# A graph layer's edge pipeline: TensorE adds source rows and attributes while it transposes them, ahead of the held rows and the counts

## The diff under test

VectorE's sum is gone, and the buffer `e_sum` is now `attr` and is not written by VectorE. TensorE multiplies the attributes of 128 edges with the identity and adds the product of the source rows with the identity to it in the same PSUM accumulation: two products in place of each transpose. These stand ahead of the held transposes and the counts in TensorE's order, and directly wait for the DMAs. The rings of source rows and attributes are freed by `turned` (the products are done) and not by the sum. ScalarE takes the exponential of `below` ahead of that of `drop`. The counting and pairing at the last steps are moved to fit.

```diff
@@ SyncE, GpSimd
-            sp.wait_ge(e_summed, NI)
+            sp.wait_ge(turned, NI)
...
-                wait(pool, e_summed, j - RE + 1)
+                wait(pool, turned, j - RE + 1)
@@ VectorE
-                if s and s.known and s.j == NI - 1:
-                    find_pair_rows()
                 r = slot.step(-1)
...
+                n = slot.step(1)
+                if n and n.known and n.j == NI - 1:
+                    count_up_to()
+                if q:
                     first_hold = q.known and q.j == 0
                     wait(dve, turned_back, q.j - 1)
...
-                n = slot.step(1)
                 if n and n.known and n.j == NI - 1:
-                    count_up_to()
                     find_block_starts()
-                if n:
-                    dve.wait_ge(gathered[n.slot], 128 * n.turn + 128)
-                    dve.wait_ge(attr_here[n.slot], 32 * n.turn + (48 if n.known and n.j == NI - 1 else 32))
-                    v.tensor_tensor(e_sum[:, n.slot], e_sum[:, n.slot], x_src[:, n.slot], ALU.add).then_inc(e_summed, 1)
+                if s and s.known and s.j == NI - 1:
+                    find_pair_rows()
@@ TensorE
                     pe.wait_ge(divided, q.j + 1)
                     for k in range(G):
                         t.transpose(back_ps[:, 1, k * P:(k + 1) * P], quot[:, now(q.slot)][:, k * P:(k + 1) * P], ident[:, :])
+                s = slot.step(1)
...
+                if s:
+                    wait(pe, weighed, s.j - 1)
+                    pe.wait_ge(attr_here[s.slot], 32 * s.turn + (48 if s.known and s.j == NI - 1 else 32))
+                    pe.wait_ge(gathered[s.slot], 128 * s.turn + 128)
+                    for k in range(G):
+                        t.matmul(msg_ps[:, s.slot % 2, k * P:(k + 1) * P], attr[:, s.slot, k].rearrange("p h c -> p (h c)"),
+                                 ident[:, :], start=True, stop=False)
+                        ins = t.matmul(msg_ps[:, s.slot % 2, k * P:(k + 1) * P], x_src[:, s.slot, k].rearrange("p h c -> p (h c)"),
+                                       ident[:, :], start=False, stop=True)
+                    ins.then_inc(turned, 1)
+                if q:
                     pe.wait_ge(held, q.j + 1)
...
                     ins.then_inc(counted, 1)
-                s = slot.step(1)
...
-                if s:
-                    pe.wait_ge(e_summed, s.j + 1)
-                    wait(pe, weighed, s.j - 1)
-                    for k in range(G):
-                        ins = t.transpose(msg_ps[:, s.slot % 2, k * P:(k + 1) * P],
-                                          e_sum[:, s.slot, k].rearrange("p h c -> p (h c)"), ident[:, :])
-                    ins.then_inc(turned, 1)
@@ ScalarE
-                    act.wait_ge(drop_made, s.j + 1)
-                    a.activation(c_ps[:, s.slot % 2, :], drop_ps[:, s.slot % 2, :], ACT.Exp).then_inc(c_made, 1)
                     act.wait_ge(below_made, s.j + 1)
                     wait(act, a_made, s.j - 1)
                     a.activation(e_exp[:, s.slot % 2, :], below[:, s.slot % 2, :], ACT.Exp).then_inc(e_made, 1)
+                    act.wait_ge(drop_made, s.j + 1)
+                    a.activation(c_ps[:, s.slot % 2, :], drop_ps[:, s.slot % 2, :], ACT.Exp).then_inc(c_made, 1)
```

More of the change, by code:

```diff
@@ L173, in gnn_resnorm @@
         x_src = sb("x_src", [P, RE, G, 2, C])
-        e_sum = sb("e_sum", [P, RE, G, 2, C])
+        attr = sb("attr", [P, RE, G, 2, C])
         same_bc = sb("same_bc", [P, RE, GROUP])
@@ L247, in gnn_resnorm @@
         gathers_open = sem("gathers_open")
-        e_summed = sem("e_summed")
         turned = sem("turned")
@@ L418, in edges @@
                         more = E - e0 - full * P
-                        sp.dma_start(e_sum[:, s.slot, :, 0, :], edge_rows(edge_attr, 0, s.j)).then_inc(attr_here[s.slot], 16)
-                        sp.dma_start(e_sum[:, s.slot, 0:full, 1, :], edge_attr[e0:e0 + full * P, :].rearrange(
+                        sp.dma_start(attr[:, s.slot, :, 0, :], edge_rows(edge_attr, 0, s.j)).then_inc(attr_here[s.slot], 16)
+                        sp.dma_start(attr[:, s.slot, 0:full, 1, :], edge_attr[e0:e0 + full * P, :].rearrange(
                             "(k p) c -> p k c", p=P)).then_inc(attr_here[s.slot], 16)
-                        sp.dma_start(e_sum[0:more, s.slot, full, 1, :], edge_attr[e0 + full * P:E, :]).then_inc(
+                        sp.dma_start(attr[0:more, s.slot, full, 1, :], edge_attr[e0 + full * P:E, :]).then_inc(
                             attr_here[s.slot], 16)
@@ L425, in edges @@
                         for half in range(2):
-                            sp.dma_start(e_sum[:, s.slot, :, half, :], edge_rows(edge_attr, half, s.j)).then_inc(
+                            sp.dma_start(attr[:, s.slot, :, half, :], edge_rows(edge_attr, half, s.j)).then_inc(
                                 attr_here[s.slot], 16)
@@ L908, in edges @@
                         t.transpose(back_ps[:, 1, k * P:(k + 1) * P], quot[:, now(q.slot)][:, k * P:(k + 1) * P], ident[:, :])
+                s = slot.step(1)
+                if s and s.known and s.j == NI - 1:
+                    pe.wait_ge(p_dve, SUMS_MADE)
+                    t.matmul(below_ps, before_w[:, :], upto[:, :, 1], start=True, stop=True)
+                    t.matmul(total_ps, ones[:, :], upto[:, :, 1], start=True, stop=True).then_inc(p_pe, 1)
+                if s:
[9 more added lines that the diff above has]
+                if q:
                     pe.wait_ge(held, q.j + 1)
@@ L992, in _ @@
                 for half in range(2):
-                    act.dma_start(e_sum[:, j, :, half, :], edge_rows(edge_attr, half, j)).then_inc(attr_here[j], 16)
+                    act.dma_start(attr[:, j, :, half, :], edge_rows(edge_attr, half, j)).then_inc(attr_here[j], 16)
             for c in range(2):
```

## The program it belongs to

```python
# N = 50000 nodes, E = 50000 edges sorted by dst, 64 channels
msg = relu(x[src] + edge_attr) + EPS
m = segment_max(msg, dst)
e = exp(msg - m[dst])
denom = segment_sum(e, dst)
agg = segment_sum(e / denom[dst] * msg, dst)
out = agg + x
h = relu(layer_norm(out @ W1.T + b1, g1, be1))       # 128 wide
result = layer_norm(x + h @ W2.T + b2)
```

## Where the time went without the edit

| | |
|---|---|
| median of 3 runs | 956.03 us (954.58 to 956.97) |
| profiled execution | 959.65 us, its span 957.9 us |
| busy share of the span | PE 77%, VectorE 79%, ScalarE 74%, GpSimd 60% |
| edge sums (L776), 49 of them | first at 36.2 us, last at 556.6 us |
| from one edge sum to the next, on average | (556.6 - 36.2) / 48 = 10.84 us |
| edge stage, then node stage | to about 580 us, and from about 620 us |

### Profiler output for the unedited kernel

One profiled execution on the slowest core, in us unless ns is written; L12 is line 12 of the kernel. 1 busy time (PEld: TensorE's weight loads), 2 busy tenths in 40 slices (PEclk: granted clock), 3 DMA queues, 4 the chain that ended last, 5 costly groups with the idle time before them and its releaser, 6 DMA issues.

```text
span 957.9 us, 14310 instructions
## 1 busy us (share of the span) xinstructions
PE 736.1 (77%) x3014; PEld 444.3 (46%) x3014; DVE 754.1 (79%) x1303; ACT 712.4 (74%) x1570; POOL 578.1 (60%) x602
## 2 busy tenths in 40 slices
PE   1577776768777857767677751999999999999996
PEld 1233433334333334333333320666666666666664
DVE  5688778887788887888878881588888888888887
ACT  0576677676776677766677530799999999999997
POOL 7777777777777776677766002755555555555540
PEclk9966677675757587676776665899999999999998
DMA  6334334433344433344334113233333444444431
GB/s 105 49 80 92 92 92 114 102 91 92 90 98 108 99 91 89 95 111 97 90 89 108 44 44 96 80 115 111 112 107 110 115 112 107 110 115 107 112 97 49
DMA packets 157188, 91.42 MB, mean 95 GB/s; under 512 B 71339, under 2 KB 147749, under 8 KB 157157
## 3 DMA queue, kind: packets, MB, share of 16 engines
q1 hardware_dynamic: 131890, 64.54, 24.3%
q0 software_dynamic: 18880, 25.73, 13.6%
q10 hardware_dynamic: 6392, 0.90, 0.7%
HBM read 52.31 MB, written 38.79 MB: 95 GB/s over the span
## 4 chain that ended last, share of the span: by engine, by line
ACT 22%; DVE 12%; issue 11%; PE 10%; DMA 1%; DVEq 1%; ACTq 0%; POOL 0%; SPq 0%; POOLq 0%
ACT below L1091 7%; ACT e_msg L1073 6%; DVE row_out L849 3%; ACT z_sq L1078 3%; ACT o_t L1096 2%; DVE hold L764 2%; PE psum L962 2%; ACT z_log L1101 2%; PE psum L918 2%; PE psum L890 2%; PE psum L911 1%; DVE psum L756 1%; PE psum L933 1%; PE psum L892 1%; DVE state L738 1%
## 5 line engine op out<-in xcount | busy, mean ns | idle before, releaser
L495 POOL DMA_INDIRECT x_src<-in_x_dram,src_idx x368 | 362.3, 985 | 122.9 <-issue 108.6
L518 POOL DMA_INDIRECT log_d<-seg_rows,pair_row x196 | 186.4, 951 | 154.9 <-DVE o_sum L825 107.8
L1057 ACT ACTIVATE off_p<-node_ids,minus_p 128x128 bf16<-128x128 bf16 x392 | 119.2, 388 | 25.8 <-DVE mid_int L613 25.8
L704 DVE TENSOR_TENSOR_SCAN state<-same_bc,state,psum 128x512 f32<-128x512 f32 x49 | 62.8, 1281 | 83.1 <-PE psum L933 83.1
L890 PE MATMUL psum<-state,ident 128*128 128x512 f32 x98 | 86.5, 979 | 46.3 <-DVE state L704 46.3
L962 PE MATMUL psum<-below,mean_w 128*128 128x512 f32 x196 | 110.6, 646 | 10.8 <-ACT below L1091 4.7
L816 DVE SCALAR_TENSOR_TENSOR e_msg<-psum,b_c,e_exp 128x512 f32<-128x512 f32 x98 | 73.6, 751 | 51.1 <-ACT e_exp L1086 51.1
L954 PE MATMUL psum<-w_t,e_msg 128*128 128x64 f32 x784 | 108.3, 281 | 1.7 <-ACT e_msg L1073 1.7
L1048 ACT ACTIVATE row_out<-psum,eps_col 128x1024 f32<-128x1024 f32 x49 | 54.6, 1114 | 71.8 <-PE psum L911 71.8
L911 PE MATMUL psum<-ident,hold 128*128 128x128 f32 x196 | 46.9, 384 | 72.8 <-DVE hold L764 72.8
L970 PE MATMUL psum<-o_t,w_t 128*128 128x256 f32 x392 | 101.7, 382 | 0.5 <-ACT o_t L1096 0.5
(11 more groups left out here) (172 smaller groups left out, 1437.7 us busy)
## 6 DMA issues: line engine op xcount, KB each, us to landing
seg_rows<-row_out SPq DMA_DIRECT2D x98, 256.0 KB, 2.9
x_src<-in_x_dram SPq DMA_DIRECT2D x97, 128.0 KB
out_dram<-row_out SPq DMA_DIRECT2D x97, 128.0 KB, 1.8
e_sum<-in_edge_attr_dram SPq DMA_DIRECT2D x91, 128.0 KB, 2.5
x_src<-in_x_dram,src_idx POOLq DMA_INDIRECT x368, 2.5
log_d<-seg_rows,pair_row POOLq DMA_INDIRECT x196, 2.6
e_sum<-in_edge_attr_dram ACTq DMA_DIRECT2D x6, 128.0 KB, 4.1
x_src<-in_x_dram,src_slot POOLq DMA_INDIRECT x24, 2.9
```

What stands on the lines that cost most here:

```text
L495: nc.gpsimd.indirect_dma_start(out=x_src[:, slot, k, half, :], out_offset=None, in_=x, in_offset=bass.IndirectOffsetOnAxis(ap=which, axis= ...
L518: nc.gpsimd.indirect_dma_start(out=agg[:, j % 4, 2 * q:2 * q + 2, :].rearrange("p k c -> p (k c)"), out_offset=None, in_=seg_rows[0:NO_ROW ...
L1057: ins = a.activation(off_p[:, 2 * k + half, :], node_ids[:, :], ACT.Abs, bias=minus_p[:, bass.ds(h.j * G + k, 1), half])
```

## Measured

The edit saved 2.6% of the run time.

The changed kernel takes 931.67 us (median of 4 runs, 930.95 to 935.18) against 956.5 us for the kernel before in the same comparison: a ratio of 0.9744, 95% interval 0.9706 to 0.9782. The span of the profiled execution fell from 957.9 to 929.2 us, by 28.7 us.

What follows compares the result with a forecast made beforehand. The edge step was to be bounded by the VectorE and TensorE chain, with GpSimd's gathers near; 10.2 to 10.3 us a step saves some 28 us, nothing in the node stage, giving 928 us, range 907 to 965.

Steps and rivals of the forecast that it cites:

- the wait behind the held transposes and the counts: Edge stage, old kernel: VectorE stands still 1.90 us a step for message transposes queued on TensorE; its end sets the step.
- the step would be 10.2 to 10.3 us: Edge stage, 49 steps: forecast length of a changed step, from about 10.8 us, saving some 28 us in all.
- the chain of VectorE and TensorE: Edge stage: chain scan, quotient, two sets of TensorE work, next scan; 9.3 us at the higher clock, 11 us at 0.8 of it.
- eight gathers: GpSimd, edge stage: gathers issued per step, 980 ns each with about 295 ns between, 10.2 us; a near second bound.
- the 46 us: Edge stage: most that could be won, last rows landing no earlier than about 510 us against a last sum at 556.6 us.
- the last rows could land at about 510 us: End of edge stage: earliest landing of the last gathered rows, counted from gather 24 at 37 us at GpSimd's pace.
- Sixteen passes: TensorE, each edge step: eight products in two passes each replace four transposes (1.06 us); 2.6 us higher clock, 4.2 to 4.5 lower.
- The clock: TensorE's granted clock in the edge stage: filled gaps should lift it from 0.72 to about 0.9.
- the way to the other side: Slower case, chance 0.24: clock stays near 0.7, TensorE's about 11.3 us of work bounds the edge step, kernel about 980 us.
- Taking the sum off VectorE: VectorE, edge stage: loses the sum, 667 ns a step; its own step becomes about 8.8 us.

## Afterwards

### Why the prediction was right

The main cause of the 25 us: TensorE's new order took away the wait behind the held transposes and the counts, VectorE caught up with the gathers, and from there GpSimd's gathers set the end. The last scan began 37.5 us after the last gather before the change and 8.8 us after it now, while the last gather began at 521.0 and 521.2 us. The gathers themselves became no faster at all. With the new order and VectorE's sum kept, the kernel took 943.11 us, ratio 0.9831 (0.9791 to 0.9871), about 16 of the 25 us.

So what was won is mostly a head start, and it can be spent once. The rows of three steps are gathered before the first scan. The changed kernel uses them up at 8.35 us a step until the tenth scan at 116.7 us, and from there it takes 10.54 us a step, the gathers' pace, against 10.86 us before.

That the gathers bound it shows in the end time. In every kernel where products or sums waited for gathers, the span ends about the same time after the last gather begins; elsewhere it is later:

| kernel | last gather begins, us | span, us | difference, us |
|---|---|---|---|
| changed | 521.2 | 929.2 | 408.0 |
| changed, VectorE's sum kept | 536.1 | 944.8 | 408.7 |
| changed, comparison made twice | 519.3 | 926.5 | 407.2 |
| changed, reduction added | 509.5 | 917.8 | 408.3 |
| changed, six gathers of eight | 442.1 | 873.5 | 431.4 |
| before | 521.0 | 957.9 | 436.9 |
| before, six gathers of eight | 511.7 | 952.8 | 441.1 |
| changed, products in the old place | 634.1 | 1077.3 | 443.2 |

Point by point:

- That the wait behind held transposes and counts set the old step: right. With two of eight gathers left out the kernel before stayed at 957.32 us, ratio 0.9985. With the products put back into the old place the changed kernel took 1079.11 us, so the arithmetic pays only in the new order.
- That the step would be 10.2 to 10.3 us: the average is right, 10.18 us, but partly by luck. The prediction named two bounds, the chain of VectorE and TensorE (9.3 to 11 us) and eight gathers (10.2 us), and did not say which sets the step; of the 46 us that the gathers would leave it took 28. The gathers set it. With two of eight left out the changed step fell to 9.00 us and the kernel to 874.55 us, so the chain is shorter than forecast, while the gathers' pace is longer, 10.54 us from the tenth step on. The two errors go opposite ways, and the average fell between them because the first nine steps, on rows gathered ahead, took 8.35 us each.
- That the last rows could land at about 510 us: too early by some 14 us. The last gather began at 521.2 us and a landing, from the start of the issue to the rows in place, takes 2.5 us. The term that was mis-sized is the length of a gather: it was taken as 980 ns, as before, and became 1011 ns from 100 to 520 us. That the earlier end is within reach shows where a reduction added on VectorE moved the collisions: mean 984 ns against 1013 ns over the whole run, last gather at 509.5 us, 920.57 us.
- Sixteen passes at 2.6 us at the higher clock and 4.2 to 4.5 us at the lower: measured 2.03 and 3.78 us. The clock was forecast at about 0.9 and came to 0.81 to 0.87 in the edge stage, from about 0.7. It reached 0.88 with two gathers left out. So the way to the other side, a clock near 0.7 with 11.3 us of TensorE's work a step, did not come: TensorE was busy 47.70 of 60 us late in the edge stage, some 8.4 us of a step of 10.54 us. Neither error mattered, because TensorE did not bound the step.
- Taking the sum off VectorE was priced at 667 ns a step. Its real worth lay elsewhere. With the sum kept and the order new, the kernel took 943.11 us; the 15.6 us between the two profiled spans are gathers stretched to 1054 ns, and 84 of 296 gathers were over 1.05 us there, against 46 of 304 without the sum (100 to 500 us). By the timelines, gathers that begin during the sum itself lose 6.4 us over the whole stage, and those that begin during VectorE's quotient 15.6 us instead of 5.6 us.

Open: that two SBUF operands are what holds a gather is inferred from which operations overlap the long ones; no run changed an operation's operands alone. Where the collisions fall was not controlled: the time won by the added reduction is shown to come from shorter gathers, but the same step could fall otherwise in another kernel. And no run took ScalarE's swapped exponentials alone: they stand in the kernel of 943.11 us, and in the one of 1079.11 us, a single run.

### What to carry to other kernels

A wait is worth its length only until the next engine sets the step: read that engine's pace (here eight gathers of 1.0 us and 0.30 us between them) before pricing anything else, and see how far ahead it starts, because that lead is won only once. In an order that engines keep, put the work that releases the next step ahead of work that is only stored or counted. When a stage is bound by GpSimd's DMA issue, look at which VectorE operations run while a gather is issued, and not at VectorE's busy share.

### What the runs showed of the hardware

A gather's issue on GpSimd takes 0.94 us, and up to 1.6 us when it begins while VectorE runs an operation with two operands from SBUF. Stretched ones end about 0.8 us after that operation does, wherever in it they began (0.81 to 0.83 us for all 46 in the changed kernel), and none that had begun before it was stretched there: a gather 0.27 us into the comparison ended 0.81 us behind it, and so did one 0.28 us into the first of two comparisons in a row, with the second still running. None of 196 gathers in the changed kernel that overlap neither such operation was over 1.05 us, though scans with one operand in PSUM ran beside them. The spacing of starts agrees with the spans: 1.80 us from the gather at 312.33 us to the next, 1.25 us where nothing collided.

The Trainium skill, "SBUF — State Buffer", section "Who interferes with whom", says that a VectorE instruction with two SBUF inputs contends with a GpSimd instruction that reads SBUF, and that a probe showed no DMA stalled by `tensor_tensor`, with a reason that it calls inferred: descriptor generation needs the write interface and `tensor_tensor` takes only the read interface. The first agrees with the stretched gathers here, whose row numbers lie in SBUF; that reading them is what waits was not tested. The second does not hold for these gathers: the comparison is a `tensor_tensor`, and 34 of the 56 gathers that overlap it in the changed kernel were stretched. The Trainium skill says in the same section that `tensor_reduce` never contends on this chip, which agrees with none stretched among the 49 gathers that overlap the added reduction (100 to 500 us).
